# Vision tower with a mixture of experts: the expert stage follows in the attention block without a barrier, its first eight tiles taken from rows routed early

**Profile.** The page is one execution under the profiler, slowest core; times in us unless marked ns, Lnnn a source line. Parts: engine busy times, 40 slices in busy tenths (PEclk is TensorE's granted clock), DMA queues, the critical chain, the costliest instruction groups (busy, mean ns, idle before and its releaser), DMA issues. The chain is left out here.

```text
span 479.4 us, 12116 instructions
## 1 busy us (share of the span) xinstructions
PE 397.1 (83%) x3006; PEld 318.0 (66%) x3007; DVE 283.9 (59%) x1037; ACT 307.7 (64%) x1018; POOL 195.3 (41%) x378
## 2 busy tenths in 40 slices
PE   4869899999865178899999999999899882399992
PEld 4646666676634156678878778878677772399992
DVE  2345655766655335577887787887577545145551
ACT  1456567777752034688888889889588742167771
POOL 1414434333321222345445446445556546034443
PEclk9989899999975555899999999999899965599997
DMA  5566656655440497335435434500111112133331
GB/s 188 171 194 165 222 168 169 194 175 177 116 139 18 134 408 273 111 114 184 151 121 184 152 113 157 185 15 17 30 39 37 42 41 73 42 79 89 98 85 40
DMA packets 46732, 61.22 MB, mean 128 GB/s; under 512 B 23144, under 2 KB 39356, under 8 KB 45664
## 3 DMA queue, kind: packets, MB, share of 16 engines
q1 hardware_dynamic: 41392, 47.98, 32.0%
q10 hardware_dynamic: 2592, 7.08, 4.7%
q0 software_dynamic: 2704, 5.65, 4.0%
HBM read 43.70 MB, written 34.54 MB: 163 GB/s over the span
## 5 line engine op out<-in xcount | busy, mean ns | idle before, releaser
L518 ACT ACTIVATE ex<-s,less 128x64 f32<-128x64 f32 x144 | 36.3, 336 | 16.6 <-DVE less L682 15.5
L1082 ACT ACTIVATE ex<-bank,less 108x108 f32<-108x108 f32 x176 | 44.5, 361 | 0.9 <-DVE less L1381 0.9
L859 POOL TENSOR_TENSOR rstd<-ve,pow_col 108x1 f32<-108x1 f32 x66 | 39.5, 598 | 5.2
L1470 POOL DMA_INDIRECT out<-res,to x25 | 24.0, 962 | 42.6 <-DVE res L1593 41.7
L412 PE MATMUL bank<-w,patch 128*128 128x128 f32 x216 | 32.1, 305 | 9.1 <-DMA patch<-patches 6.8
L1007 PE MATMUL bank<-v,pT 108*108 108x68 f32 x352 | 38.8, 265 | 0.4 <-ACT pT L1107 0.4
L1553 ACT ACTIVATE hT<-bank,first_w 128x128 f32<-128x128 f32 x100 | 28.6, 369 | 14.6 <-PE bank L1520 14.6
L1007 PEld LDWEIGHTS bank<-v,pT 108*108 108x108 f32 x352 | 36.7, 181 | 1.2 <-ACT pT L1107 0.7
L412 PEld LDWEIGHTS bank<-w,patch 128*128 128x128 f32 x216 | 28.8, 213 | 9.9 <-DMA w<-weights 5.4
L676 DVE TENSOR_TENSOR s<-bank,bs 128x512 f32<-128x512 f32 x18 | 12.4, 691 | 38.7 <-DMA bs<-bd_dram 38.7
L856 POOL TENSOR_TENSOR ve<-mv,eps_ 108x1 f32<-108x1 f32 x66 | 13.1, 198 | 53.5 <-DVE mv L1262 53.4
(11 more groups left out here) (215 smaller groups left out, 1183.1 us busy)
## 6 DMA issues: line engine op xcount, KB each, us to landing
sorted_dram<-empty SPq DMA_DIRECT2D x16, 1217.4 KB, 6.0
bd_dram<-bd SPq DMA_DIRECT2D x18, 508.0 KB, 2.9
patch<-patches ACTq DMA_DIRECT2D x18, 384.0 KB, 3.3
bs<-bd_dram SPq DMA_DIRECT2D x36, 128.0 KB, 3.2
W_sb<-W SPq DMA_DIRECT2D x1, 2064.0 KB, 12.5
W_sb<-W SPq DMA_DIRECT2D x1, 2048.0 KB, 13.7
rest<-sorted_dram SPq DMA_DIRECT2D x25, 65.0 KB, 1.9
nt<-sorted_dram SPq DMA_DIRECT2D x25, 64.0 KB
```

The source lines that it names most:

```text
L518: e = nc.scalar.activation(ex[t.par][:, h * IMAGES:(h + 1) * IMAGES], s1[t.par][:, h, :], ACT.Exp, bias=less[t.par][:, h:h + 1])
L859: nc.gpsimd.tensor_tensor(rstd[t.par][:, :], ve[t.par][:, :], pow_col[0:G, :], ALU.pow)\
L1082: e = nc.scalar.activation(ex[t.par][:, h, :], S[0:G, h // HALF, (h % HALF) * G:(h % HALF + 1) * G], ACT.Exp, bias=less[t.par][:, h:h + 1])
L1470: pool.indirect_dma_start(out=out, out_offset=bass.IndirectOffsetOnAxis(ap=to[t.par][:, 0:1], axis=0), in_=res[t.par][:, :], in_offset=Non ...
```

**Old kernel.**

| | before |
|---|---|
| time, median of 3 (us) | 481.41 (476.63 to 482.63) |
| profiled execution: its time, span (us) | 481.16, 479.4 |
| mean granted TensorE clock | 0.886 |
| busy PE / PEld / DVE / ACT / POOL (us) | 397.1 / 318.0 / 283.9 / 307.7 / 195.3 |
| DMA moved | 61.22 MB |

**Reference program.**

```python
h = _layernorm(x + o, ln1_g, ln1_b)              # [2304, 128] = t
probs = softmax(t @ gate_W + gate_b)             # 8 experts
idx, gw = argmax(probs), max(probs)
hid = gelu(einsum('nd,edf->enf', t, W1) + b1)    # 128 -> 512
out_all = einsum('enf,efd->end', hid, W2) + b2   # 512 -> 128
out = out_all[idx] * gw                          # the chosen expert alone
return h_in + out
```

**Patch.** The barrier and the clearing of semaphores between the second and third block are gone: each engine goes on with its part of the expert stage in the second block's instruction stream. The first eight tiles are now tiles known to be full from the first two routing batches (1944 rows over 8 experts have at least 8 whole tiles of 128): an extra count over two batches, an early list of eight tiles and the first two weight copies are put into the last attention steps, tile 0 waits only for the 18 scatters of those batches, and tile 8 for the list and the scatters of the last batch. The rest of the list (17 tiles) is made between the first expert steps on VectorE. Five scatters of the second batch instead of four go inside the pipeline, three instead of four after it. The transposes of the expert tiles use other PSUM banks (those of the scores), and SyncE's expert loop starts two double steps later. On ScalarE `early_weights` moves ahead of `exponentials` within a step.

```diff
+EARLY = (SECOND_END * IMG_G * POSITIONS - EXPERTS * (P - 1) + P - 1) // P
...
+def count_batches(nc, out, route, batches):
+
+    for batch in range(batches):
+        mm = nc.tensor.matmul(out, route["ones_b"][:, :], route["hot_sum_b"][:, batch, :], start=(batch == 0),
+                              stop=(batch == batches - 1))
+    return mm
...
-        nc.clear_and_free_semaphores(own)
-        nc.all_engine_barrier()
-        own.clear()
-        with ExitStack() as ctx2:
-            block2(nc, ctx2, part_sem, banks, col, W("ident"), W1_sb, W2_sb, b2_sb, experts_in, sorted_dram, out, route, sorted_in)
...
+            experts = block2(nc, ctx1, part_sem, banks, col, W("ident"), W1_sb, W2_sb, b2_sb, experts_in, sorted_dram, out,
+                             route, sorted_in, sorted_last, tiles_listed)
...
+        experts.sync(sp)
...
-        def send_row(g):
+        def send_row(g, landed=sorted_in):
             rows = G if g < GROUPS - 1 else LASTG
             pool.indirect_dma_start(out=sorted_dram,
                                     out_offset=bass.IndirectOffsetOnAxis(ap=route["slot"][0:rows, g:g + 1], axis=0),
-                                    in_=sent[0:rows, g, :], in_offset=None).then_inc(sorted_in, 16)
+                                    in_=sent[0:rows, g, :], in_offset=None).then_inc(landed, 16)
...
-            for g in range(2):
-                send_row(FIRST_END + 2 * (t.n - SECOND_END - 1) + g)
+                for g in range(3):
+                    send_row(FIRST_END + g)
+            else:
+                for g in range(2):
+                    send_row(FIRST_END + 3 + g)
...
-        for g in range(FIRST_END + 4, SECOND_END):
+        for g in range(FIRST_END + 5, SECOND_END):
             send_row(g)
         pool.wait_ge(s["slots_done1"], 3)
         for q in kept:
             pool.wait_ge(q, 16 * GROUPS // 2)
         for g in range(SECOND_END, GROUPS):
-            send_row(g)
+            send_row(g, sorted_last)
+        experts.gpsimd(pool)
...
-                rank_batch(nc, AT["logits"][0:G, EXPERTS:(b - a + 1) * EXPERTS], route, batch, a, b)\
-                  .then_inc(s["ranks_done1"], 1)
+                mm = rank_batch(nc, AT["logits"][0:G, EXPERTS:(b - a + 1) * EXPERTS], route, batch, a, b)
+                if batch == 1:
+                    pe.wait_ge(s["hot_ready1"], 6)
+                    mm = count_batches(nc, AT["logits"][0:G, (b - a + 1) * EXPERTS:(b - a + 2) * EXPERTS], route, 2)
+                mm.then_inc(s["ranks_done1"], 1)
...
+            if t.n == SECOND_END:
+                chain(nc.vector.tensor_scalar(route["sure"][:, :], AT["logits"][0:G, (b - a + 1) * EXPERTS:(b - a + 2) * EXPERTS],
+                                              float(1 - P), None, ALU.add))
+
+        def tiles_of(counts, tiles):
+
+            chain(nc.vector.tensor_tensor(route["over_t"][:, :, :], over(counts, 2, TILES, [G, EXPERTS, TILES]),
+                                          over(V("tile_lo", rows_=G), 1, EXPERTS, [G, EXPERTS, TILES]), ALU.is_gt))
+            chain(nc.vector.tensor_reduce(tiles, route["over_t"][:, :, :], X, ALU.add))
+
+        def starts_of(tiles):
+            chain(nc.vector.tensor_tensor(route["sofar"][:, :, :], over(tiles, 1, EXPERTS, [G, EXPERTS, EXPERTS]),
+                                          V("lower", rows_=G).rearrange("p (a b) -> p a b", a=EXPERTS), ALU.mult))
+            chain(nc.vector.tensor_reduce(route["start"][:, :], route["sofar"][:, :, :], X, ALU.add))
+
+        def owners_past(tiles, count):
+            chain(nc.vector.tensor_tensor(route["end"][:, :], route["start"][:, :], tiles, ALU.add))
+            chain(nc.vector.tensor_tensor(route["past"][:, 0:count, :],
+                                          over(V("tile_no", 0, count, rows_=G), 2, EXPERTS, [G, count, EXPERTS]),
+                                          over(route["end"][:, :], 1, count, [G, count, EXPERTS]), ALU.is_ge))
+
+        def skip_regions(count):
+            chain(nc.vector.tensor_tensor(route["skipped"][:, 0:count, :], route["past"][:, 0:count, 0:EXPERTS - 1],
+                                          over(route["skip"][:, 0:EXPERTS - 1], 1, count, [G, count, EXPERTS - 1]), ALU.mult))
+
+        def places_to(first, last, base):
+            count = last - first
+            chain(nc.vector.tensor_reduce(route["place_f"][:, 0:count], route["skipped"][:, 0:count, :], X, ALU.add))
+            chain(nc.vector.tensor_tensor(route["place_g"][:, 0:count], route["place_f"][:, 0:count], base, ALU.add))
+            chain(nc.vector.tensor_copy(route["place"][:, first:last], route["place_g"][:, 0:count]))
+
+        def owners_to(first, last):
+            count = last - first
+            chain(nc.vector.tensor_reduce(route["owner_f"][:, 0:count], route["past"][:, 0:count, :], X, ALU.add))
+            chain(nc.vector.tensor_scalar(route["owner_c"][:, 0:count], route["owner_f"][:, 0:count], float(EXPERTS - 1), None,
+                                          ALU.min))
+            nc.vector.tensor_copy(route["owner"][:, first:last], route["owner_c"][:, 0:count]).then_inc(tiles_listed, 1)
+            dve.wait_ge(tiles_listed, 1 if first == 0 else 2)
+
+        def list_early(t):
+            if not isinstance(t.n, int) or t.n != SECOND_END + 1:
+                return
+            tiles_of(route["sure"][:, :], route["full"][:, :])
+            starts_of(route["full"][:, :])
+            owners_past(route["full"][:, :], EARLY)
+            chain(nc.vector.tensor_scalar(route["skip"][:, :], route["full"][:, :], -1.0, float(REGION_TILES), ALU.mult, ALU.add))
+            skip_regions(EARLY)
+
+        def place_early(t):
+            if not isinstance(t.n, int) or t.n != SECOND_END + 2:
+                return
+            places_to(0, EARLY, V("tile_no", 0, EARLY, rows_=G))
+            owners_to(0, EARLY)
+
+        def fetch_early(t):
+            if not isinstance(t.n, int) or t.n != GROUPS - 1:
+                return
+            dve.wait_ge(experts_in, 48)
+            experts.fetch_first(dve)
+            chain(nc.vector.tensor_scalar(route["room"][:, :], route["start"][:, :], -1.0, float(EARLY), ALU.mult, ALU.add))
+            chain(nc.vector.scalar_tensor_tensor(out=route["taken"][:, :], in0=route["room"][:, :], scalar=0.0,
+                                                 in1=route["full"][:, :], op0=ALU.max, op1=ALU.min))
+
+        def list_late(t):
+            if not isinstance(t.n, int):
+                return
+            rest = SLOT_TILES - EARLY
+            if t.n == 0:
+                tiles_of(U0[0:G, LAST_BATCH * EXPERTS:(LAST_BATCH + 1) * EXPERTS], route["tiles_e"][:, :])
+                chain(nc.vector.tensor_tensor(route["left"][:, :], route["tiles_e"][:, :], route["taken"][:, :], ALU.subtract))
+                starts_of(route["left"][:, :])
+                chain(nc.vector.tensor_scalar(route["beyond"][:, :], route["taken"][:, :], float(REGION_TILES), None, ALU.add))
+            if t.n == 2:
+                owners_past(route["left"][:, :], rest)
+                chain(nc.vector.tensor_tensor(route["skip"][:, 0:EXPERTS - 1], route["beyond"][:, 1:EXPERTS],
+                                              route["tiles_e"][:, 0:EXPERTS - 1], ALU.subtract))
+                skip_regions(rest)
+            if t.n == 3:
+                chain(nc.vector.tensor_scalar(route["from_no"][:, 0:rest], V("tile_no", 0, rest, rows_=G),
+                                              route["taken"][:, 0:1], None, ALU.add))
+                places_to(EARLY, SLOT_TILES, route["from_no"][:, 0:rest])
+            if t.n == 4:
+                owners_to(EARLY, SLOT_TILES)
...
-            (gate_sums, 3), (gate_reciprocals, 3), (gate_probs, 3), (norm5, 8), (scale4, 4), (fourth_residual, 7),
+            (gate_sums, 3), (gate_reciprocals, 3), (gate_probs, 3), (norm5, 8), (place_early, 8), (scale4, 4), (fourth_residual, 7),
...
+            (list_early, 8),
+            (first_part, 3), (mix, 3), (reciprocals, 6), (divide, 6), (gate_scores, 2), (put, 8), (fetch_early, 8), (keep_logits, 8),
...
+        experts.vector(dve, list_late)
...
-    NT, YB = banks[0:2], banks[2:4]
+    NT, YB = [banks[4][:, p, :] for p in range(2)], banks[2:4]
...
+            if isinstance(t.n, int) and t.n == 0:
+                sp.wait_ge(tiles_listed, 1)
+            if isinstance(t.n, int) and t.n == EARLY:
+                sp.wait_ge(tiles_listed, 2)
...
-                sp.wait_ge(sorted_in, 16 * GROUPS)
+                sp.wait_ge(sorted_in, 16 * SECOND_END)
+            if isinstance(t.n, int) and t.n == EARLY:
+                sp.wait_ge(sorted_last, 16 * LAST_BATCH)
...
+    def fetch_first(dve):
+
+        register = dve.alloc_register("expert_ahead")
+        for i in range(2):
+            dve.reg_load(register, owner[0:1, i:i + 1])
+            e = dve.snap(register, min_val=0, max_val=EXPERTS - 1)
```

(60 more changed lines are left out.)

**Effect.** The kernel now needs 1.5% less time.

| | before | after |
|---|---|---|
| time, median (us) | 482.02 (476.63 to 483.05, 4 runs) | 474.27 (473.86 to 475.99, 4 runs) |
| ratio of the two, 95% interval | | 0.9854 (0.9812 to 0.9896) |
| profiled execution: its time, span (us) | 481.16, 479.4 | 473.86, 472.0 |
| busy PE / DVE / POOL (us) | 397.1 / 283.9 / 195.3 | 392.4 / 287.3 / 195.4 |

The kernel is 1.5% faster, clear of noise; by the medians that is 7.75 us.

A forecast was written before the change was run, and what follows sets the result against it. Nothing is saturated in the gap before the first tile; from there TensorE bounds the kernel. From 481.4 us, 7.4 us gained by the earlier tile 0 and 1.0 us charged for added work give 475 us, range 470.5 to 480 us.

The forecast's parts named there:

- TensorE waits 12.42 us for the first tile: Before the expert stage: TensorE idle 12.42 us until 415.18 us, then busy 43.53 of 44.00 us with unchanged matmuls.
- Tile 0 hangs on the third of GpSimd's scatters behind its loop: Start of expert stage: last needed scatter starts at 400.81 us, over at 401.80; tile 0 at 407.8 instead of 415.2 us.
- The landing: Between tile 0's last needed scatter and its load: 0.76 + 2.92 = 3.7 us from the end of the descriptors.
- about 412.7 us: Late scatters beside the first expert tiles: the last starts at 408.00 us and has landed by about 412.7 us.
- 2.3 forecast: Load of tile 0 after the landing: 1.77 us plus about 0.5 us of issue, entered as 2.3 us.
- Eight tiles cover the late scatters and the late list: First expert tiles: at least 17 us of work, to about 425 us, so the gain isn't given back at tile 8.
- The added work costs 1 us together: Last attention steps and first expert tiles: about 16 small VectorE operations, two weight copies, one earlier scatter, interleaved list; 1 us.
- where it was feared: Last attention steps: added VectorE work, about 0.2 to 0.3 us per operation, partly in front of the last group's residuals.
- 7.4 us were forecast: Start of expert stage: tile 0 at 407.8 us against 415.2 us, 7.4 us gained.
- The strongest way to the slower side: Last group delayed, TensorE starved of weights: 4 us over charge, 482 us; doubled 492 us; chance 0.04 of over 2% slower.

**Why the prediction was right, and where its sum was off.**

The main cause: TensorE no longer idles while the rows of the last routing batch are scattered and all engines meet at the barrier, since the first expert tile (tile 0) needs neither. From the last count matmul to the first expert transpose it took 12.84 us before and 3.39 us after, 9.45 us less. The changed kernel took 474.3 us against 482.0 before; 475 was predicted, between 470.5 and 480.

The gain needs both halves of the change at once. With the barrier gone, but tile 0 waiting for the rows of all groups, the kernel took 483.3 us (before, on the same chip: 480.9), because the last late scatter starts at 408.6 us and only then can the load go out, at 411.0. With the early tiles kept, but barrier and clearing put back, it took 482.6 us, because the barrier holds SyncE behind the same scatters: they end at 410.4 us, and the load goes out at 415.0. One wait hides behind the other, and taking away either alone made the kernel no faster.

Step by step:

- *TensorE waits 12.42 us for the first tile, and bounds the kernel from there on; its work doesn't change.* Right: the expert stage took 54.35 us from the first transpose to the last group of matmuls, 54.72 before.
- *Tile 0 hangs on the third of GpSimd's scatters behind its loop, and reaches TensorE at 407.8 us.* It came at 406.61. The dependence was right; two terms of the sum were mis-sized, in opposite directions. The landing was put at 3.7 us from the end of the scatter's descriptors; it took 2.71 us from the scatter's start, 1.73 us from its end (402.80 to 404.53). The chain of before had been misread: its line "issue 0.76" and the 2.92 us behind it are the wait for the next tile's scatter and that scatter from its start to its landing, not two parts that follow the descriptors (the "about 412.7 us" for the last late scatter's landing rests on the same misreading, and its own terms give 412.6). That 469.44 us is the next scatter's start stands in the timeline of before:

```profile
469.44 0.96 POOL L1470 DMA_INDIRECT out<-res,to  x1 [0.80 <-DVE res L1593]
```

  And the third scatter started at 401.82 us, 1.0 us later than the one of before that it was taken from. From its landing tile 0 took 2.1 us, with 2.3 forecast.
- *Eight tiles cover the late scatters and the late list.* Right: the last late scatter started at 408.88 us, TensorE reached the ninth tile at 424.16 us, and no wait appears there. The late list costs a hole of 0.65 us at the fourth tile, whose weights VectorE copies only behind a part of the list.
- *The added work costs 1 us together.* Some of it lies where it was feared. VectorE's six list operations end right where the last group's residual starts. The timeline, first of after, then the same residual of before:

```profile
395.36 0.47 PE L1063 MATMUL bank<-w,oT 128*108 128x128 f32 x2 [0.44 <-ACT oT L1120]
...
396.73 0.17 DVE L1311 CAST owner<-owner_c 108x8 int32<-108x8 f32 x1
396.93 0.29 DVE L1478 TENSOR_TENSOR y<-bank,xb_all 108x128 f32<-108x128 f32 x1
```

```profile
396.11 0.29 DVE L1375 TENSOR_TENSOR y<-bank,xb_all 108x128 f32<-108x128 f32 x1 [1.48 <-PE bank L1041]
```

  Before, VectorE had idled 1.48 us for TensorE's product; now the product is there at 395.83 us and waits 1.1 us for the list. What this costs in the whole can't be read off the time: from the first kept logits to the last count matmul the kernel before took 174.7 us in its one trace, and the seven traces together range from 173.4 to 178.3 us, the changed kernel alone from 173.4 to 175.2. The three traces whose granted clock fell alike, between 386 and 388 us, have 174.7 us before, 175.2 us for the changed kernel and 175.1 us for it with tile 0 waiting for all rows, which would make it about half a microsecond; with so few traces that is an estimate.
- *What the sum lacked:* the end. From the last output scatter to the end of the span the kernel took 4.79 us before and 6.48 us after. All four traces in which the expert stage ran on in the attention's block have 6.48 to 6.52 us, the three with a block of its own 4.73 to 4.79 us. It isn't the semaphores left uncleared: with the barrier back and the clearing left out the end took 4.73 us. Nor is it the last transfer: its data move within 1.7 us of the scatter's start before and after, and 3.09 us before, 4.78 us after follow in which nothing shows as busy. What in the long block does it stays open. This gives back 1.7 of the 9.45 us.

The predicted gain was 6.4 us and the measured one 7.75 us by the medians (7.40 us between the two traces). Tile 0's transpose came 8.6 us earlier, although the attention ended 0.9 us later, where 7.4 us were forecast; the missed end took 1.7 us back, and the charge of 1 us stood in its place. So the mechanism was right, and the closeness of the sum is partly luck: its errors cancel in part. The strongest way to the slower side, a starved expert stage and a delayed last group, shows only as the 0.65 us hole and the 1.1 us wait.

The Trainium skill, "DMA: Bandwidth & Descriptors", section "Anatomy of one DMA — SWDGE (gpsimd) path", states a fixed part of about 2.0 us for a DMA plus the bytes over 436 GB/s, which gives an estimate of 2.26 us for the 108 rows of 1032 bytes of a scatter. Here a scatter took 2.1 to 3.1 us from its start, median 2.7, in the trace of before: the median lies 0.4 us above the estimate, and the measured value is the one to use. With the median of 2.7 us tile 0 would have been put at 400.81 + 2.7 + 2.3 = 405.8 us.

**What to carry to other kernels.**

An idle gap at a stage's border can have several waits under one another; before either is taken away alone, work out from the trace when the first work could start with only that one gone. Here it started at 415 us with both, and measured at 413 us without the barrier, 417 us without the row dependency, 407 us without both. Let the next stage begin with a part whose inputs are complete early, in the same instruction stream, and let it be long enough (here eight of 25 tiles, 17.6 us of the 54 us stage) to cover what comes late. In a chain of waits a DMA piece may begin at its issuing instruction's start, so check the timeline before adding the instruction's own time to it.

**What the runs showed of the hardware.**

- A kernel whose last block was the long one ended 1.7 us later after its last scatter started (6.48 to 6.52 us in four traces, against 4.73 to 4.79 us in the three whose last block was a short one). The last data had moved 1.7 us after that start in both kinds; the extra time lies behind them, and the cause is open.
- Clearing the second block's semaphores was worth 1.1 us in the gap (13.19 against 12.11 us, one trace each, and not visible in the times). From the end of GpSimd's last scatter instruction to the next load, clearing and barrier took 4.4 us before (408.89 to 413.31) and 4.6 us when put back; the barrier alone took 3.5 us (412.61 to 416.13).
- The granted clock fell from 2.4 to 1.2 GHz at different points of the same code in two executions of one kernel: at 388 to 392 us it was 0.50 in one and 1.00 in the other, and the same eight matmuls took 1.65 and 0.95 us.
